# Two mean-aggregation layers of a graph network without register loops, and a residual added by an accumulating DMA from GpSimd

## What was changed

Both mean layers are written out step by step with constant addresses: `in_order` replaces `run_steps` in `mean_block`. The index copy and the tiny multiply on GpSimd go, and the gathers read the indices in place. The degree is now counted by a column of ones behind each gathered row, so that the aggregating matmul of layer B has 257 columns and the two matmuls of one column go. The two one-hot operations of a step become one with broadcast operands. The gated block writes x1 straight into the output; layer C no longer loads x1, adds it on VectorE and stores it from SyncE, but GpSimd issues a DMA that adds y to the output. The y ring of layer C has 8 buffers in place of 6.

```diff
+def in_order(count, stages):
+
+    deepest = max(lag for lag, _ in stages)
+    for s in range(count + deepest):
+        for lag, body in stages:
+            if 0 <= s - lag < count:
+                body(s - lag)
...
         gated_block(nc, N, PAIRS, TAIL, iota, ident, ones16, eps, w_sb, bias3, wide["b2"], lng_sb, lnb_sb,
-                    lane_of["dst"], row_of["dst"], x, msg_rows, x1_rows, h2_rows, banks, e, slots["src"], counted)
+                    lane_of["dst"], row_of["dst"], x, msg_rows, out, h2_rows, banks, e, slots["src"], counted)
...
         mean_block(nc, "B", N, PAIRS, TAIL, iota, ident, ones16, eps, w_sb["wt0"], bias3["bb0"],
-                   wide["g0"], wide["beta0"], lane_of["src"], row_of["src"], rdeg, h2_rows, rows[0:MR + N, :], None, y_rows, banks)
+                   wide["g0"], wide["beta0"], lane_of["src"], row_of["src"], rdeg, h2_rows, rows[0:MR + N, :], y_rows, False, psum)
...
         mean_block(nc, "C", N, PAIRS, TAIL, iota, ident, ones16, eps, w_sb["wt1"], bias3["bb1"],
-                   wide["g1"], wide["beta1"], lane_of["src"], row_of["src"], rdeg, y_rows, rows, x1_rows, out, banks)
+                   wide["g1"], wide["beta1"], lane_of["src"], row_of["src"], rdeg, y_rows, rows, out, True, psum)
...
 def mean_block(nc, name, N, K, TAIL, iota, ident, ones16, eps, w, bias, g_wide, b_wide, lane_of, row_of, rdeg,
-               own_rows, table, residual_rows, result, banks):
-
-
-
-
-    U = 6
-    last_layer = residual_rows is not None
+               own_rows, table, result, last_layer, psum):
+
+    R, G = 6, 3
+    RY = 8 if last_layer else R
+    WIDE = D if last_layer else D + 1
...
-        hb = ring("hb", 6, [P, 512])
-        nb = ring("nb", 6, [P, 2, D])
-        rows_now = ring("rows_now", 6, [P, 2], I32)
+        hb = ring("hb", R, [P, 512])
+        nb = ring("nb", R, [P, 2, D + 2])
...
-        tick = sb("tick", [P, 2])
...
-        y = ring("y", 6, [P, 512])
+        y = ring("y", RY, [P, 512])
...
-        if last_layer:
-            xb = ring("xb", 6, [P, 512])
-            res = ring("res", 6, [P, 512])
-        agg_ps, ht_ps, z_ps, deg_ps = banks[0:2], banks[2:4], banks[4:6], banks[6:8]
-
...
+        agg_ps = [psum[:, 2 * m:2 * m + 2, :] for m in range(2)]
+        ht_ps = [psum[:, 4 + m, :] for m in range(2)]
+        z_ps = [psum[:, 6 + m, :] for m in range(2)]
...
-                def load(i, c):
-                    k = U * i + c
-                    wait(sp, hm_ready, k - 5)
-                    full = not (isinstance(k, int) and k == K - 1)
-                    lanes = P if full else TAIL
-                    sp.dma_start(hb[c % 6][0:lanes, :], pair_rows(own_rows, k) if full else last_rows(own_rows, k, lanes)).then_inc(h_in[c % 6], 16)
...
-                def load_residual(i, c):
-                    k = U * i + c
-                    wait(sp, res_ready, k - 5)
-                    full = not (isinstance(k, int) and k == K - 1)
-                    lanes = P if full else TAIL
-                    sp.dma_start(xb[c % 6][0:lanes, :],
-                                 pair_rows(residual_rows, k) if full else last_rows(residual_rows, k, lanes)).then_inc(x_in[c % 6], 16)
...
-                def store(i, c):
-                    k = U * i + c
-                    full = not (isinstance(k, int) and k == K - 1)
-                    lanes = P if full else TAIL
-                    sp.wait_ge(res_ready if last_layer else y_ready, k + 1)
-                    b = res if last_layer else y
-                    sp.dma_start(pair_rows(result, k) if full else last_rows(result, k, lanes),
-                                 b[c % 6][0:lanes, :]).then_inc(stored[c % 6], 16)
-
-                if last_layer:
-                    run_steps(sp, K, U, [(0, load), (9, load_residual), (15, store)])
-                else:
-                    run_steps(sp, K, U, [(0, load), (14, store)])
...
+                def load(k):
+                    wait(sp, hm_ready, k - R + 1)
+                    sp.dma_start(hb[k % R][0:lanes_of(k), :], rows_of(own_rows, k)).then_inc(h_in[k % R], 16)
+
+                def store(k):
+                    sp.wait_ge(y_ready, k + 1)
+                    sp.dma_start(rows_of(result, k), y[k % RY][0:lanes_of(k), :]).then_inc(stored[k % RY], 16)
+
+                in_order(K, [(0, load)] if last_layer else [(0, load), (14, store)])
...
             def _(pool):
-                pool.memset(tick[:, :], 0.0).then_inc(cleared, 1)
-                pool.wait_ge(cleared, 1)
-
-                def copy_rows(i, c):
-                    k = U * i + c
-                    wait(pool, nb_in[c % 6], 32 * (i + c // 6))
-                    pool.tensor_copy(rows_now[c % 6][:, :], row_of[:, bass.ds(2 * k, 2)]).then_inc(rows_copied, 1)
-
-                def gather(i, c):
-                    k = U * i + c
-                    wait(pool, agg_done, k - 5)
-                    pool.wait_ge(rows_copied, k + 1)
-                    if isinstance(k, int) and k < 6:
-                        pool.memset(nb[c][:, :, :], 0.0).then_inc(cleared, 1)
-                        pool.wait_ge(cleared, k + 2)
-                    anchor_on_pool(pool, tick)
+                for m in range(R):
+                    pool.memset(nb[m][:, :, :], 0.0).then_inc(cleared, 1)
+                pool.wait_ge(ones_set, R)
+
+                def gather(k):
+                    wait(pool, agg_done, k - R + 1)
                     for j in range(2):
                         pool.indirect_dma_start(
-                            out=nb[c % 6][:, j, :], out_offset=None, in_=table,
-                            in_offset=bass.IndirectOffsetOnAxis(ap=rows_now[c % 6][:, j:j + 1], axis=0),
-                            bounds_check=table.shape[0] - 1, oob_is_err=False).then_inc(nb_in[c % 6], 16)
-
-                run_steps(pool, K, U, [(0, copy_rows), (0, gather)])
+                            out=nb[k % R][:, j, 0:D], out_offset=None, in_=table,
+                            in_offset=bass.IndirectOffsetOnAxis(ap=row_of[:, 2 * k + j:2 * k + j + 1], axis=0),
+                            bounds_check=table.shape[0] - 1, oob_is_err=False).then_inc(nb_in[k % R], 16)
+
+                def add_to_result(k):
+                    pool.wait_ge(y_ready, k + 1)
+                    pool.dma_start(rows_of(result, k), y[k % RY][0:lanes_of(k), :],
+                                   accum_op=ALU.add).then_inc(stored[k % RY], 16)
+
+                in_order(K, [(0, gather), (17, add_to_result)] if last_layer else [(0, gather)])
 
             @block.tensor
             def _(pe):
-                def aggregate(i, c):
-                    k = U * i + c
+                def aggregate(k):
                     pe.wait_ge(hot_made, k + 1)
-                    pe.wait_ge(nb_in[c % 6], 32 * (i + c // 6 + 1))
+                    pe.wait_ge(nb_in[k % R], 32 * (k // R + 1))
                     wait(pe, hm_ready, k - 1)
-                    if not last_layer:
-                        wait(pe, deg_raised, k - 1)
-
-                        halves = hot[c % 2][:, :, :].bitcast(BF16).rearrange("p j (n w) -> p j n w", w=2)
-                        for j in range(2):
-                            pe.matmul(deg_ps[c % 2][:, 2 * j:2 * j + 1], halves[:, j, :, 1], ones16[:, 0:1], start=True, stop=True)
...
                     for j in range(2):
-                        last = pe.matmul(agg_ps[c % 2][:, j * D:(j + 1) * D], hot[c % 2][:, j, :], nb[c % 6][:, j, :],
+                        last = pe.matmul(agg_ps[k % 2][:, j, 0:WIDE], hot[k % 2][:, j, :], nb[k % R][:, j, 0:WIDE],
                                          start=True, stop=True)
                     last.then_inc(agg_done, 1)
...
-                run_steps(pe, K, U, [(1, aggregate), (3, turn), (5, layer)])
+                in_order(K, [(1, aggregate), (3, turn), (5, layer)])
...
-                def silu(i, c):
-                    k = U * i + c
-                    if last_layer:
-                        wait(act, res_ready, k - 5)
-                    else:
-                        wait(act, stored[c % 6], 16 * (i + c // 6))
+                def silu(k):
+                    wait(act, stored[k % RY], 16 * (k // RY))
                     act.wait_ge(v_ready, k + 1)
-                    act.activation(y[c % 6][:, :], v[c % 2][:, :], ACT.Silu).then_inc(y_ready, 1)
-
-                run_steps(act, K, U, [(4, ht_out), (SC + 1, silu), (7, root), (6, square)])
+                    act.activation(y[k % RY][:, :], v[k % 2][:, :], ACT.Silu).then_inc(y_ready, 1)
+
+                act.wait_ge(ss_set, 2)
+                in_order(K, [(4, ht_out), (SC + 1, silu), (7, root), (6, square)])
...
+                dve.wait_ge(cleared, R)
+                for m in range(R):
+                    dve.memset(nb[m][:, :, D:D + 2], 1.0).then_inc(ones_set, 1)
+
+                def one_hot(k):
                     wait(dve, agg_done, k - 1)
-                    for j in range(2):
```

(180 more changed lines are left out.)

1 line of the change is left out of this document (removed).

## The computation

```python
def _gnn_layer(x, row, col, W, b, g, beta):
    agg = segment_sum(x[col], row, num_segments=n)
    deg = maximum(segment_sum(ones, row, num_segments=n), 1.0)[:, None]
    h = (x + agg / deg) @ W.T + b
    hn = (h - mean(h)) * rsqrt(var(h) + EPS) * g + beta
    return silu(hn)

x = x + L0(h, ...)                       # x1
h = maximum(_layernorm(x), 0.0)
x = x + layer_C(layer_B(h))              # layer_B: W0, b0, g0, beta0; layer_C: W1, ...
```

## The kernel as it stood

| | before |
|---|---|
| median of 3 runs | 3285.78 us (3284.54 to 3285.98) |
| span of the profiled execution | 3281.0 us |
| layer B, roughly | 1860 to 2550 us of the span |
| layer C, roughly | 2560 to 3281 us of the span |
| busy over the span | PE 88%, DVE 79%, ACT 73%, POOL 69% |
| DMA engines, layer B / layer C | 0.62 / 0.81 busy |

### Its profile

How to read it: one execution, slowest core, us unless ns; L and a number is a source line. 1 busy time by engine, 2 the same in 40 slices (tenths; PEclk the granted TensorE clock), 3 DMA queues, 4 the chain that set the end, 5 groups by cost and what they waited for, 6 DMA issues and landing times. The chain is left out here.

```text
span 3281.0 us, 74224 instructions
## 1 busy us (share of the span) xinstructions
PE 2882.6 (88%) x15684; PEld 2288.5 (70%) x15684; DVE 2596.0 (79%) x9105; ACT 2379.8 (73%) x5401; POOL 2254.3 (69%) x3396
## 2 busy tenths in 40 slices
PE   3767666499999999999998699999996899999997
PEld 1333333288888888888887588888885777777775
DVE  4767777578888888888887488888886788889888
ACT  1434444378888888888888388888886677777777
POOL 4777777576666666666663577777774777777774
PEclk9777877699999999999999799999998999999999
DMA  3222222334444444454444366666664688888886
GB/s 89 78 84 95 92 90 90 111 118 159 158 159 162 160 158 158 158 163 160 157 157 137 117 191 193 192 192 191 192 191 134 207 251 250 250 249 255 252 247 203
DMA packets 315743, 545.49 MB, mean 166 GB/s; under 512 B 80575, under 2 KB 83560, under 8 KB 315523
## 3 DMA queue, kind: packets, MB, share of 16 engines
q1 hardware_dynamic: 233696, 438.90, 40.9%
q0 software_dynamic: 78400, 103.22, 11.7%
q10 hardware_dynamic: 3554, 2.45, 0.3%
HBM read 389.78 MB, written 231.70 MB: 189 GB/s over the span
## 5 line engine op out<-in xcount | busy, mean ns | idle before, releaser
L1397 POOL DMA_INDIRECT C_nb<-rows,C_rows_now x392 | 429.1, 1095 | 145.9 <-issue 138.6
L1037 POOL DMA_INDIRECT mb<-rows,rows_now x392 | 407.5, 1040 | 175.9 <-issue 175.0
L1397 POOL DMA_INDIRECT B_nb<-rows,B_rows_now x392 | 401.8, 1025 | 157.7 <-issue 157.4
L1441 PE MATMUL bank<-wt_sb,C_ht 128*128 128x256 f32 x1568 | 395.6, 382 | 0.0
L1078 PE MATMUL bank<-w_sb,ht 128*128 128x256 f32 x1568 | 394.6, 381 | 0.0
L1441 PE MATMUL bank<-wt_sb,B_ht 128*128 128x256 f32 x1568 | 392.8, 380 | 0.0
L1098 PE MATMUL bank<-w_sb,r 128*128 128x256 f32 x1568 | 371.1, 380 | 3.0 <-ACT r L1159 3.0
L1098 PEld LDWEIGHTS bank<-w_sb,r 128*128 128x128 f32 x1568 | 283.0, 190 | 33.9 <-ACT r L1159 3.5
L1441 PEld LDWEIGHTS bank<-wt_sb,C_ht 128*128 128x128 f32 x1568 | 269.3, 192 | 46.3 <-issue 0.6
L1078 PEld LDWEIGHTS bank<-w_sb,ht 128*128 128x128 f32 x1568 | 268.4, 191 | 45.9 <-issue 0.3
L1441 PEld LDWEIGHTS bank<-wt_sb,B_ht 128*128 128x128 f32 x1568 | 267.3, 190 | 45.5
(11 more groups left out here) (211 smaller groups left out, 8260.0 us busy)
## 6 DMA issues: line engine op xcount, KB each, us to landing
xb<-in_x_dram SPq DMA_DIRECT2D x195, 256.0 KB
x_rows<-x1b SPq DMA_DIRECT2D x195, 256.0 KB
rows<-h2b SPq DMA_DIRECT2D x195, 256.0 KB
B_hb<-rows SPq DMA_DIRECT2D x195, 256.0 KB
rows<-B_y SPq DMA_DIRECT2D x195, 256.0 KB
C_hb<-rows SPq DMA_DIRECT2D x195, 256.0 KB
C_xb<-x_rows SPq DMA_DIRECT2D x195, 256.0 KB, 3.6
out_dram<-C_res SPq DMA_DIRECT2D x195, 256.0 KB
```

Of the source, the lines that this page charges most:

```text
L1037: pool.indirect_dma_start(out=mb[c % 8][:, j, :], out_offset=None, in_=msg_rows, in_offset=bass.IndirectOffsetOnAxis(ap=rows_now[c % 8][:, ...
L1397: pool.indirect_dma_start(out=nb[c % 6][:, j, :], out_offset=None, in_=table, in_offset=bass.IndirectOffsetOnAxis(ap=rows_now[c % 6][:, j: ...
L1441: last = pe.matmul(part, ht[c % 2][:, f, j, :], w[:, f, :], start=False, stop=(f == 1))
```

## Forecast, written ahead of the run

GpSimd was taken to bound both layers before; after, TensorE layer B and GpSimd layer C. Layer C's 67 us lost less layer B's 31 saved gave 36, cut to about 30 us slower: 3316 us, range 3200 to 3395.

## Timing with the edit

The kernel now needs 0.84% less time.

The changed kernel took 3258.12 us (median of 4 runs, 3256.57 to 3260.22) against 3285.88 us before on the same chip: a ratio of 0.9916, 95% interval 0.9902 to 0.9930, or 0.84% faster. The prediction was 3316 us, slower.

A forecast was written before the change was run, and what follows sets the result against it.

The forecast's parts named there:

- That GpSimd sets the pace before, with TensorE close behind: Layers B and C before: GpSimd paces at 3.41 and 3.66 us a step; TensorE 99% and 93% busy.
- The rows that the forecast added up: Layer B before: GpSimd rows shown fill 391.1 of 430 us, at 3.41 us a step.
- Layer B, forecast 3.25 us a step and 31 us saved: Layer B: GpSimd needs 2.86 us, TensorE binds alone at 3.25 us a step; 31 us saved over 196 steps.
- Layer C, forecast 4.0 us a step and 67 us lost: Layer C: a third DMA outweighs copy and multiply on GpSimd; 0.34 us more a step, 67 us over 196 steps.
- The terms: Layer C, GpSimd's step: 2.8 us for two gathers plus 1.2 us for the third DMA, 4.0 us together.
- Two gathers with their idle time: Layer C on GpSimd: 2.8 us a step, gathers shortening a little as idle time behind the multiply goes.
- the third DMA: Layer C on GpSimd: the accumulating DMA takes 1.2 us, below a gather's 1.47, since it reads no indices.
- its own sum: Whole kernel: 67 us lost in layer C less 31 saved in layer B, 36 us, cut to about 30 slower.
- Two side remarks of the forecast: Layer C: gathers beside less busy VectorE may cost layer B's time; DMA engines at 0.81 get relief, no new bound.
- The way to the other side: Layer C: third DMA of only 0.6 us leaves TensorE's 3.4 us a step, saves 50 us, kernel 3205; faster 0.38.

## Looking back

### Why the prediction was wrong

**The main cause of the measured time.** Layer B became 35.4 us shorter and layer C 6.7 us longer, which leaves a kernel 0.84% faster. In layer B the change took work off both engines that were full: with the degree matmuls alone put back on TensorE it lost 24.9 us again, with the index copy and the tiny multiply alone put back on GpSimd 61.4. In layer C the relief of GpSimd is there as well, but the adding DMA takes it back: it holds GpSimd for 1.03 us a step, GpSimd needs 3.77 us a step where TensorE needs 3.25, and layer C takes 760.2 us. With the adding DMA made a plain store and nothing else changed (x1 is then left out of the sum) it takes 672.2 us. Where the same written-out kernel loads the residual, adds it on VectorE and stores from SyncE as before, it takes 671.8 us, against 753.5 before the change, and the kernel 0.9649 of the time before. The register loops and the two separate one-hot operations went too, and no run put them back alone; their part isn't shown.

**That GpSimd sets the pace before, with TensorE close behind, was right.** Before, a step of layer B took 3.41 us, and GpSimd's gathers show no wait for TensorE. The rows that the forecast added up fill 391.1 of 430 us; the tiny multiply, which they leave out, fills the rest (before, 2050 to 2480 us):

```profile
L80 POOL TENSOR_TENSOR B_tick<-B_tick 128x1 f32<-128x1 f32 x126 | 29.5, 234 | 10.8
```

TensorE was even closer than said: with the two one-column matmuls alone put back it was busy throughout at 3.39 us a step. With the copy and multiply alone put back GpSimd was full at 3.57 us; that is more than the 3.41 us of before, so it shows that they had to go, and not by how much GpSimd led in the register loops.

**Layer B, forecast 3.25 us a step and 31 us saved because TensorE would bind alone without its small matmuls, was right.** It measured 3.25 us and 35.4 us, with GpSimd waiting for TensorE.

**Layer C, forecast 4.0 us a step and 67 us lost, was the step that failed.** The mechanism was right: GpSimd stayed the limit and its step grew, from 3.66 to 3.77 us. The terms were too large. Two gathers with their idle time take 2.74 us (2.8 was put down), and the third DMA 1.03 (1.2). The price of the third was taken down from the 1.47 us of a gather with the idle time before it. But that idle time, 0.30 us after the change, belongs to indirect DMAs: ahead of 146 adding DMAs the trace has 0.2 us in all. The two terms are 0.23 us too high together, 45 us over 196 steps. The steady loss is 0.11 x 196 = 21 us, not 67. The forecast of a slower kernel hung on these two terms: with the measured ones its own sum is 21 - 31 = -10 us.

Two side remarks of the forecast came out in part. It took 6 us off for gathers that might cost as little as in layer B once VectorE is less busy: VectorE went from 89% to 70%, and a gather from 1.10 to 1.07 us, not to layer B's 1.01. It said that the DMA engines would get relief: they moved fewer bytes, but were 0.83 busy after 0.81.

**The ends of layer C were left out of the sum.** The rise of 21 us isn't all seen: layer C as a whole grew by 6.7 us. The sum took all 196 steps to be alike, but the third DMA starts only when the first rows are through the pipeline, 17 steps behind the gathers. The first gather of layer C, the first adding DMA, the first gather of the 19th step and the last gather show this, after (start us, duration us):

```profile
2501.83 1.00 POOL L1377 DMA_INDIRECT C_nb<-rows,row_of_src  x1 [1.09 <-DVE C_nb L1466]
...
2548.94 1.06 POOL L1384 DMA_DIRECT2D out_dram<-C_y  x1
2550.29 1.08 POOL L1377 DMA_INDIRECT C_nb<-rows,row_of_src  x1 [0.30 <-issue]
...
3219.72 1.00 POOL L1377 DMA_INDIRECT C_nb<-rows,row_of_src  x1 [0.30 <-issue]
```

and before, the same three gathers:

```profile
2531.51 1.06 POOL L1397 DMA_INDIRECT C_nb<-rows,C_rows_now  x1 [0.57 <-issue]
...
2596.70 1.12 POOL L1397 DMA_INDIRECT C_nb<-rows,C_rows_now  x1
...
3247.68 1.22 POOL L1397 DMA_INDIRECT C_nb<-rows,C_rows_now  x1 [0.30 <-issue]
```

The first 18 steps took 65.2 us before and 48.5 after, 16.7 less: the copies and multiplies are gone, the six clearings of buffers stand ahead of the first gather, and only the last of these steps has an adding DMA yet. From there to the last gather it is 651.0 us before and 669.4 after, 18.4 more. From the last gather to the end of the span (3281.0 and 3256.4 us) it is 33.3 and 36.7 us, 3.4 more, with 18 adding DMAs still to issue after the change; the start up to the first gather is 1.6 us longer. That makes the 6.7 us.

So where the sum had 36 us more, the span came out 24.6 us shorter. Of these 60 us, 45 are from the two terms, 15 from the ends and 4 from layer B, less the 4 us by which the part ahead of layer B came out longer. That part ended between 1823 and 1834 us in all kernels run with the same code there, and its length is not put down to the change.

**The way to the other side was named, with a TensorE limit that was too high.** The forecast said that with a third DMA of 0.6 us layer C would fall to TensorE's 3.4 us a step and the kernel to 3205 us. A plain store from GpSimd takes 0.58 us, and with it layer C ran at 3.25 us a step and the kernel took 3181 us against 3293 us before on the same chip. The 3.4 came from TensorE's busy share of 93% of a 3.66 us step; with GpSimd out of its way it needed 3.25 us, so a busy share of an engine that waits for another gave too high a limit.

**It is the adding that costs, and it costs on GpSimd.** The adding DMA sends 128 packets of data a step and holds GpSimd for 1.03 us. Cut to half the rows, so that it sends 64 packets, it still holds it for 0.98 us; a plain store of all the rows, 64 packets too, takes 0.58 us. Less traffic in the DMA engines hardly shortens it: with the copy and multiply put back they were 0.75 busy in layer C in place of 0.83, and the adding DMA took 1.02 us. Part of the price is there only while the gathers run, and which part of that work causes it wasn't tried. Past the last gather, where GpSimd waits for ScalarE between two DMAs, the adding one takes 0.85 us:

```profile
3234.80 0.85 POOL L1384 DMA_DIRECT2D out_dram<-C_y  x1 [3.92 <-ACT C_y L1455]
```

and the plain store 0.54:

```profile
3151.84 0.54 POOL L1384 DMA_DIRECT2D out_dram<-C_y  x1 [4.23 <-ACT C_y L1454]
```

That only GpSimd can issue it is what the Trainium skill says (DMA: Bandwidth & Descriptors, section SWDGE vs HWDGE vs iDMA: accumulating in a DMA is open to the software path alone); no run here tried another engine. The Trainium skill also says (Perfetto Trace Analysis, section DMA Instruction — SWDGE (GPSIMD)) that such an interval on GpSimd ends when the descriptors are written, not when the data has moved. The trace agrees: 1.03 us on GpSimd, 4.8 us from issue to landing. Why GpSimd is held 0.3 to 0.4 us longer for an addition stays open.

### What to carry to other kernels

Before moving work to an engine, add up its whole step there, with the idle time in front of each kind of instruction kept apart, and set it against the step of the next engine in line: here 2.74 us of gathers beside TensorE's 3.25 left room for half a microsecond, and an adding DMA needs one. In a pipeline, count too the steps at either end that run without the new work: here the ends hid two thirds of the steady loss. A change of two parts is best timed in its parts, since a net of 0.84% here hides a gain of 3.5% and a loss of 2.7%. And where two engines run at nearly the same pace, taking work off one of them alone shows little: with GpSimd relieved and the small matmuls kept on TensorE, layer B got 10.5 of the 35.4 us.

### What the runs showed of the hardware that had not been expected

- GpSimd spends 0.58 us on a plain store of 256 KB and 1.03 us on an adding one (0.54 and 0.85 us once there are no more gathers). An indirect one of 128 KB takes 1.00 to 1.07 us in the changed kernel, with 0.30 us of idle time ahead of each and none ahead of the direct ones.
- Adding loads the DMA engines as well: in layer C they were 0.82 busy at 175 GB/s with the adding DMA (2650 to 3200 us) and 0.65 at 202 GB/s with the plain one (2650 to 3150 us).
- With the residual added on VectorE (99% busy, DMA engines at 0.88) a gather in layer C took 1.32 us of GpSimd; with a plain store in its place (VectorE 81%, DMA 0.65) it took 1.03 us. Which of the two loads stretches it, or whether it depends on what VectorE runs, wasn't tried.
